# Clamping every second unit of scores on GpSimd in an audio tower (tokenizer, attention, routed experts)

### What is the reference?

```python
q, k, v = ...                       # 16 heads of size 16, from layernorm(h)
scores = einsum('bhqd,bhkd->bhqk', q, k) * hs ** (-0.5)
p = softplus(scores)
p = p * p
p = p * causal
attn = p / (sum(p, axis=-1, keepdims=True) + 1e-09)
out = einsum('bhqk,bhkd->bhqd', attn, v)
h = h + out @ w_proj.T + b_proj
...
logits = x_flat @ W_router.T + b_router        # x_flat = layernorm(h)
weights = softmax(logits); top 2 of 8 experts; each expert keeps its first `capacity` tokens
h = h + sum over kept experts: weight * (relu(x @ experts_inter[e]) @ experts_out[e])
```

### Which lines change?

Odd units (1, 3, 5, 7) are clamped by GpSimd, even ones by VectorE; there are two semaphores in place of one, and ScalarE's logarithm waits for the one of its unit. The lists of SyncE, GpSimd, ScalarE, VectorE and TensorE are new: the same steps, in another order and with other lags. GpSimd's `places` and `lists` of a pair come some iterations later than before. Before the last pair's `spread_rden`, TensorE runs 12 filler products in place of 26.

```diff
+                def clamp(n, w):                       # GpSimd
+
+                    pool.wait_ge(exp_done, n * UNITS + w + 1)
+                    pool.tensor_scalar(probs[w % RING], probs[w % RING], LN_MAX, None, ALU.min).then_inc(clamp_odd, 1)
+                    pool.wait_ge(clamp_odd, n * (UNITS // 2) + w // 2 + 1)
+
                 steps = [
-                    (0, lambda n: places(n)),
-                    (0, lambda n: lists(n, 0)),
-                    (0, lambda n: lists(n, 1)),
-                    (0, lambda n: lists(n, 2)),
+                    (4, lambda n: clamp(n, 7)),
+                    (7, lambda n: places(n)),
+                    (7, lambda n: lists(n, 0)),
+                    (3, lambda n: clamp(n, 1)),
+                    (7, lambda n: lists(n, 1)),
+                    (7, lambda n: lists(n, 2)),
+                    (3, lambda n: clamp(n, 3)),
+                    (3, lambda n: clamp(n, 5)),
                 ]
...
                 def loga(n, w):
-                    act.wait_ge(clamp_done, n * UNITS + w + 1)
+                    act.wait_ge(clamp_odd if w % 2 else clamp_even, n * (UNITS // 2) + w // 2 + 1)
                     act.activation(probs[w % RING], probs[w % RING], ACT.Ln, bias=1.0).then_inc(ln_done, 1)
...
                     dve.wait_ge(exp_done, n * UNITS + w + 1)
-                    dve.tensor_scalar(probs[w % RING], probs[w % RING], LN_MAX, None, ALU.min).then_inc(clamp_done, 1)
+                    dve.tensor_scalar(probs[w % RING], probs[w % RING], LN_MAX, None, ALU.min).then_inc(clamp_even, 1)
...
                         if g == 0 and n == PAIRS - 1:
                             pe.wait_ge(max_done, UNITS * PAIRS)
-                            for _ in range(26):
+                            for _ in range(12):
                                 pe.matmul(score[:, 0, 0:P], ident[:], ident[:], start=True, stop=True,
                                           skip_group_check=True)
```

More of the change, by code:

```diff
@@ L264, in audio_tower @@
             exp_done = sem("exp_done")
-            clamp_done = sem("clamp_done")
+            clamp_even = sem("clamp_even")
+            clamp_odd = sem("clamp_odd")
             ln_done = sem("ln_done")
@@ L412, in _ @@
                 steps = [
[L413 to L417, removed]
+                    (23, lambda n: move_rden(n)),
+                    (20, lambda n: stack(2 * n + 2)),
+                    (24, lambda n: store_tokens(n, tokens_pairs[n])),
+                    (19, lambda n: load_x(n)),
+                    (23, lambda n: store_h1(n, out_pairs[n])),
                 ]
@@ L638, in _ @@
                 steps = [
[L639 to L683, removed]
+                    (2, lambda n: take_tok(n, 1)),
+                    (4, lambda n: take_u(n, 1)),
+                    (4, lambda n: move_den(n)),
+                    (2, lambda n: guess(n, 0)),
+                    (3, lambda n: expo(n, 1)),
+                    (3, lambda n: take_v(n, 0)),
@@ new lines, in _ @@
+                    (3, lambda n: square(n, 0)),
+                    (3, lambda n: expo(n, 2)),
+                    (3, lambda n: loga(n, 1)),
+                    (3, lambda n: q_hi(n, 1)),
+                    (3, lambda n: take_v(n, 1)),
+                    (3, lambda n: loga(n, 2)),
+                    (3, lambda n: square(n, 1)),
+                    (3, lambda n: k_hi(n, 1)),
+                    (5, lambda n: x2t_copy(n, 0)),
+                    (1, lambda n: n and x_hi(n, 0)),
+                    (1, lambda n: n and x_hi(n, 1)),
@@ new lines, in _ @@
+                    (3, lambda n: expo(n, 3)),
+                    (2, lambda n: guess(n, 1)),
+                    (3, lambda n: square(n, 2)),
+                    (3, lambda n: loga(n, 3)),
+                    (3, lambda n: expo(n, 4)),
+                    (5, lambda n: x2t_copy(n, 1)),
+                    (2, lambda n: xt_hi(n, 0)),
+                    (2, lambda n: xt_hi(n, 1)),
+                    (3, lambda n: loga(n, 4)),
+                    (3, lambda n: square(n, 3)),
+                    (3, lambda n: expo(n, 5)),
@@ new lines, in _ @@
+                    (2, lambda n: q_hi(n, 0)),
+                    (3, lambda n: expo(n, 6)),
+                    (2, lambda n: k_hi(n, 0)),
+                    (3, lambda n: loga(n, 5)),
+                    (3, lambda n: square(n, 4)),
+                    (3, lambda n: take_u(n, 0)),
+                    (3, lambda n: loga(n, 6)),
+                    (3, lambda n: square(n, 5)),
+                    (3, lambda n: expo(n, 7)),
+                    (3, lambda n: loga(n, 7)),
+                    (5, lambda n: top_exps(n)),
@@ L684, in _ @@
+                    (3, lambda n: square(n, 6)),
+                    (2, lambda n: expo(n, 0)),
+                    (4, lambda n: guess2(n)),
+                    (3, lambda n: square(n, 7)),
+                    (1, lambda n: take_tok(n, 0)),
+                    (2, lambda n: loga(n, 0)),
                 ]
@@ L948, in _ @@
                 steps = [
[L949 to L986, removed]
+                    (5, lambda n: top_two(n)),
+                    (3, lambda n: soft(n, 6)),
+                    (1, lambda n: n and x_lo(n, 1)),
+                    (4, lambda n: residual(n)),
@@ new lines, in _ @@
+                    (3, lambda n: soft(n, 7)),
+                    (2, lambda n: clamp(n, 0)),
+                    (5, lambda n: weights(n)),
+                    (4, lambda n: norm2(n)),
+                    (2, lambda n: soft(n, 0)),
+                    (1, lambda n: front_a(n)),
+                    (1, lambda n: front_b(n)),
+                    (5, lambda n: read_ranks(n)),
+                    (3, lambda n: divide(n)),
+                    (2, lambda n: clamp(n, 2)),
+                    (2, lambda n: soft(n, 1)),
@@ new lines, in _ @@
+                    (2, lambda n: q_lo(n, 1)),
+                    (1, lambda n: front_c(n)),
+                    (2, lambda n: k_lo(n, 1)),
+                    (2, lambda n: soft(n, 2)),
+                    (3, lambda n: scale_heads(n, (0,))),
+                    (3, lambda n: scale_heads(n, (1,))),
+                    (3, lambda n: scale_heads(n, (2,))),
+                    (1, lambda n: front_d(n)),
+                    (2, lambda n: soft(n, 3)),
+                    (2, lambda n: clamp(n, 4)),
@@ L987, in _ @@
+                    (1, lambda n: xt_lo(n, 0)),
+                    (1, lambda n: xt_lo(n, 1)),
+                    (2, lambda n: soft(n, 4)),
+                    (3, lambda n: scale_heads(n, (3,))),
+                    (1, lambda n: q_lo(n, 0)),
+                    (2, lambda n: clamp(n, 6)),
+                    (1, lambda n: k_lo(n, 0)),
+                    (0, lambda n: n and x_lo(n, 0)),
+                    (2, lambda n: soft(n, 5)),
                 ]
@@ L1167, in _ @@
                 steps = [
[L1168 to L1194, removed]
-                    (10, lambda n: weigh(n, 4, v[n % 2])),
-                    (10, lambda n: weigh(n, 5, v[n % 2])),
@@ L1197, in _ @@
-                    (9, lambda n: scores(n, 0)),
-                    (8, lambda n: tok_tile(n, 0)),
-                    (8, lambda n: tok_tile(n, 1)),
-                    (8, lambda n: tok_tile(n, 2)),
-                    (9, lambda n: scores(n, 1)),
-                    (10, lambda n: weigh(n, 6, v[n % 2])),
-                    (10, lambda n: weigh(n, 7, v[n % 2])),
-                    (12, lambda n: ranks(n)),
-                    (9, lambda n: values(n, 0, 0)),
-                    (9, lambda n: values(n, 0, 1)),
@@ L1207, in _ @@
-                    (9, lambda n: scores(n, 2)),
+                    (4, lambda n: spread_rden(n, (0,))),
+                    (4, lambda n: spread_rden(n, (1,))),
+                    (3, lambda n: weigh(n, 0, v[n % 2])),
+                    (4, lambda n: spread_rden(n, (2,))),
+                    (3, lambda n: scores(n, 4)),
+                    (3, lambda n: weigh(n, 1, v[n % 2])),
+                    (5, lambda n: turn_x2(n, 1)),
+                    (3, lambda n: weigh(n, 2, v[n % 2])),
@@ new lines, in _ @@
+                    (2, lambda n: turn_x(n, 0)),
+                    (2, lambda n: turn_x(n, 1)),
+                    (3, lambda n: scores(n, 5)),
+                    (4, lambda n: spread_rden(n, (3,))),
+                    (2, lambda n: qk(n, 0, 0)),
+                    (3, lambda n: scores(n, 6)),
+                    (2, lambda n: qk(n, 0, 1)),
+                    (3, lambda n: weigh(n, 3, v[n % 2])),
+                    (4, lambda n: project(n, 0)),
+                    (5, lambda n: logits(n)),
@@ new lines, in _ @@
+                    (4, lambda n: project(n, 1)),
+                    (3, lambda n: weigh(n, 4, v[n % 2])),
+                    (3, lambda n: scores(n, 7)),
+                    (4, lambda n: project(n, 2)),
+                    (3, lambda n: weigh(n, 5, v[n % 2])),
+                    (2, lambda n: scores(n, 0)),
```

(16 more changed lines are left out.)

### Where does the old version spend its time?

One profiled execution on the slowest core, in us unless ns is written; L12 is line 12 of the kernel. 1 busy time (PEld: TensorE's weight loads), 2 busy tenths in 40 slices (PEclk: granted clock), 3 DMA queues, 4 the chain that ended last, 5 costly groups with the idle time before them and its releaser, 6 DMA issues. The chain is left out here.

```text
span 1118.7 us, 26047 instructions
## 1 busy us (share of the span) xinstructions
PE 994.7 (89%) x10528; PEld 879.8 (79%) x10528; DVE 749.9 (67%) x1960; ACT 603.8 (54%) x1062; POOL 400.3 (36%) x548
## 2 busy tenths in 40 slices
PE   2598999999999999999999887259999999999996
PEld 2577877887787788778878776249999999999996
DVE  4466899999999999999999754215454453454541
ACT  2267787778778877877787751114234142242330
POOL 6000004224412431342244214763554555445514
PEclk9679999999999999999999866569999999999998
DMA  6101222132323222221321013130423335235213
GB/s 165 46 24 26 63 61 57 44 72 42 66 50 71 48 52 65 61 58 44 72 41 32 17 20 106 25 100 13 103 35 107 39 111 125 32 115 111 51 14 35
DMA packets 77960, 67.77 MB, mean 61 GB/s; under 512 B 34671, under 2 KB 72728, under 8 KB 77680
## 3 DMA queue, kind: packets, MB, share of 16 engines
q1 hardware_dynamic: 58768, 52.87, 17.3%
q0 software_dynamic: 17408, 12.85, 8.8%
q10 hardware_dynamic: 1664, 0.38, 0.2%
HBM read 36.66 MB, written 20.01 MB: 51 GB/s over the span
## 5 line engine op out<-in xcount | busy, mean ns | idle before, releaser
L1290 POOL DMA_INDIRECT out<-y,lists x64 | 115.7, 1808 | 141.3 <-DVE y L1374 132.2
L1331 ACT ACTIVATE hh<-inner 128x468 fp32r<-128x468 f32 x128 | 71.8, 561 | 171.6 <-PE inner L1420 171.6
L478 POOL TENSOR_TENSOR seen<-seen,hot_b 124x8 f32<-124x8 f32 x48 | 9.9, 207 | 400.2 <-DVE hot_b L940 397.6
L507 POOL DMA_INDIRECT table<-entry,place_i x96 | 129.9, 1353 | 39.1 <-issue 25.5
L1434 PE MATMUL rows<-w2l,hh 128*117 128x256 f32 x512 | 143.7, 281 | 0.0
L1365 DVE SCALAR_TENSOR_TENSOR hl<-inner,hh 128x468 fp32r<-128x468 f32 x128 | 82.7, 646 | 86.9 <-ACT hh L1331 86.9
L1137 PE MATMUL score<-qm,kh 32*128 32x116 f32 (+2 forms) x1536 | 135.1, 279 | 4.3 <-DVE probs_all L854 3.0
L600 ACT ACTIVATE probs_all<-score 128x744 f32<-128x744 f32 x128 | 100.9, 788 | 67.9 <-PE score L1142 66.8
L1137 PEld LDWEIGHTS score<-qm,kh 32*128 32x128 f32 (+1 forms) x1536 | 104.2, 174 | 28.2 <-issue 14.4
L854 DVE SCALAR_TENSOR_TENSOR probs_all<-score,probs_all 128x744 f32<-128x744 f32 x128 | 118.4, 926 | 5.9 <-ACT probs_all L605 5.4
L1002 PE MATMUL work<-mel_wa,xa 120*124 120x256 f32 (+1 forms) x384 | 97.8, 294 | 22.0 <-DMA xb<-xa 22.0
(11 more groups left out here) (186 smaller groups left out, 2711.7 us busy)
## 6 DMA issues: line engine op xcount, KB each, us to landing
probs_all<-in_w_in SPq DMA_DIRECT2D x8, 1024.0 KB, 5.2
xraw<-in_w_out SPq DMA_DIRECT2D x8, 1024.0 KB, 7.9
out<-h SPq DMA_DIRECT2D x16, 372.0 KB
tokens<-xn SPq DMA_DIRECT2D x16, 372.0 KB
xa<-xa SPq DMA_DIRECT2D x16, 310.6 KB
xb<-xa SPq DMA_DIRECT2D x16, 310.6 KB
xraw<-in_x SPq DMA_DIRECT2D x16, 233.8 KB, 3.9
xraw<-in_x SPq DMA_DIRECT2D x16, 232.5 KB, 3.5
```

The lines of the kernel that those rows point to most:

```text
L507: pool.indirect_dma_start(out=table_dram[:, :], out_offset=bass.IndirectOffsetOnAxis(ap=place_i[n % 2][:T, c, k:k + 1], axis=0), in_=entry ...
L1290: pool.indirect_dma_start(out=out[:, :], out_offset=bass.IndirectOffsetOnAxis(ap=lists_sb[b][:S, s, 0:1].bitcast(U32), axis=0), in_=y[:S, ...
L1331: act.activation(hh[a][:, t, :], inner[t % 4][:, 0:HALF], ACT.Relu).then_inc(inner_hi, 1)
```

### How long did it take before?

| | before |
|---|---|
| median of 3 runs | 1118.98 us |
| profiled execution, its time | 1120.39 us |
| its span | 1118.7 us |
| TensorE busy | 994.7 us, 89% |
| VectorE busy | 749.9 us, 67% |
| ScalarE busy | 603.8 us, 54% |
| GpSimd busy | 400.3 us, 36% |

### Faster or slower?

The kernel now needs 2.6% more time.

The kernel after takes 1145.54 us (median of 4 runs, 1144.36 to 1147.22), the kernel before beside it 1119.26 us: ratio 1.0257, interval 1.0221 to 1.0294. It is slower by 26 us. The profiled execution has a span of 1143.7 us, 25.0 more than before.

A forecast was written before the change was run, and what follows sets the result against it. The prediction took TensorE to bound the attention stage, with VectorE close behind. From 1118.98 us it took 15 us for the steady pairs and 2 us for the drain, near 1102 us, range 1086 to 1122.

The forecast's parts named there:

- What bounds the kernel: Attention stage: TensorE first, VectorE close behind; of some 1.75 us TensorE idle time a period, about 1.0 would close.
- The price of a clamp: On GpSimd: each clamp costs more than 0.65 us, by its memset of 2304 columns in 2.02 us; estimate 0.8 to 1.4 us.
- Sharing with VectorE: Four clamps leaving VectorE take 2.2 us off each period, about 36 to 33.6 us; port sharing only in the opposite case.
- the counter-case: Attention stage: GpSimd clamps, slowed further by port sharing, stall the exponential-to-logarithm chain about 1 us a pair; 1133 us, slower 0.17.
- What a late clamp sets off: Exponential-to-logarithm chain: slow GpSimd clamps would stall it by about 1 us a pair, giving 1133 us.
- The queue on GpSimd: GpSimd has room, but a clamp may stand behind its six indirect DMAs of 1.34 us each.
- The new lists: Steady pairs: with VectorE slack, new lists close about 1.0 of 1.75 us; 14 or 15 pairs give about 15 us.
- The drain and the experts: Drain: 2 us of gain, with fillers cut from 26 to 12, bounded at 2 to 3 us; expert stage: none.

### Why was the prediction wrong?

The main cause of the 26 us: an odd unit's clamp takes 2.07 to 2.15 us on GpSimd against 0.56 us on VectorE, and the new lists cannot hide it. ScalarE gets the unit late, VectorE is slowed beside the clamp, and TensorE, waiting for both, loses its full clock in ten of eleven periods. With the clamp cut to 8 of its 744 columns (0.25 us) and nothing else changed, the kernel took 1097.88 us, ratio 0.9814, in place of 1.0257. A point below is 0.01 of this ratio to the kernel before.

- **What bounds the kernel.** The prediction put TensorE first and VectorE close behind, with 1.75 us a pair to be won. That held: with the short clamp, which leaves the other 736 columns unclamped, a period went from 38.50 to 37.57 us, nearly the 1.0 us that was forecast.
- **The price of a clamp: the step that failed.** The prediction bounded it from below by a memset of 2304 columns in 2.02 us and estimated 0.8 to 1.4 us. The bound of 0.65 us held but was three times too low; a memset only writes, while a clamp reads and writes (that this makes the difference was not tested). From 372 to 744 columns the time rises from 1.133 to 2.065 us, 2.5 ns a column, against 0.88 for the memset. With half the columns clamped in 1.16 us, inside the estimate, the kernel took 1108.86 us, ratio 0.9915: a gain of 0.9% where 1.5% was forecast, and inside the predicted range. The Trainium skill, "GPSIMD Engine Reference", section 4.1, calls one-input work on GpSimd "roughly line-rate" beside VectorE. Here the trace disagrees: 2.07 against 0.55 us for the same 744 columns.
- **Sharing with VectorE: a term put at nothing.** The sum took 2.2 us a pair off VectorE's load; port sharing stood only in the counter-case, which named the right chain (slow clamps, port sharing, a late logarithm), with 0.17 for slower, but priced it too low. With the hand-over short but the same 2.07 us spent on a spare tile, the kernel took 1116.21 us, 1.9 points above the short clamp alone, and VectorE was busy for 388.0 us in eleven periods in place of 372.3. In the kernel after, 24.5 us of clamps left VectorE in eleven periods and its busy time fell by only 3.2 us, 0.3 a pair. The Trainium skill, "GPSIMD Engine Reference", section 8, says that GpSimd shares its SBUF interfaces with VectorE and contends with instructions that have two SBUF inputs or run in a 2-port mode. The trace agrees in part: the two-input `rb`, a short step of the layer norm, started 0.29 us into a clamp, took 0.53 us in place of 0.16 us, but the two-input `rc` and `rstd`, later in the same clamp, took 0.16 us.
- **What a late clamp sets off: a step left out.** The counter-case priced a stall at 1 us a pair, 1133 us; a period really grew by 2.24 us, and the granted clock had no term. TensorE waited over 1.1 us in each period and, 8 us later, twice 0.6 us close together; behind that its granted clock fell to 0.50 (1.2 GHz) for 3 to 7 us, in ten of eleven periods. Its busy time in eleven periods rose from 402.1 to 419.5 us for the same work. With eight filler products a pair in the gaps the clock stayed at 1.00 and the time was 1126.43 us, 2.1 points less.
- **The queue on GpSimd.** That a clamp would stand behind indirect DMAs was a worry without ground: before 62 of its 64 clamps GpSimd stood idle until ScalarE's exponential was done.
- **The new lists.** Alone, with every clamp on VectorE, they took 1108.59 us, ratio 0.9896. The prediction gave them no price of their own. The old lists with the odd clamps on GpSimd took 1126.94 us, ratio 1.0047. Neither half loses much; together they make 1.0257: the new order gains with quick hand-overs and loses with slow ones.
- **The drain and the experts.** 2 us of gain were forecast in the drain and none in the experts; the stretch that ends with the drain gained 2.9 us and the experts 0.4.

Open is how the late hand-over and the slowed VectorE divide the clock's part between them, and which of TensorE's waits bring the clock down.

### What carries over to other kernels?

Before work moves to another engine, take its time there from an instruction of the same kind, with reads and writes, on that engine; a memset of the same width gave 0.65 us where a clamp took 2.07. Count also what the moved work does to the engine that it left: here VectorE kept most of its load. Where the receiving instruction hands over to a full pipeline, its length counts as latency, and if it opens gaps on TensorE, the clock can double the loss, as it did here (2.1 of 4.4 points). When lists are laid out anew together with a move, time the lists without the move: here they were the gain and the move was the loss.

### What did the runs show of the hardware?

- GpSimd's one-input min on fp32 costs 0.25 us for 8 columns, 1.16 us for 372 and 2.07 us for 744, through the whole attention stage: about 2.5 ns a column, while VectorE needs 0.55 us for 744.
- Such a pass lengthens two-input instructions of VectorE that start early in it. The layer norm's short steps `rb`, `rc` and `rstd` on 3 columns take 0.16 us alone. `rstd` took 0.78 us when started 0.04 us into a clamp of 744 columns, `rb` 0.53 us at 0.29 us, and in the run with the spare tile `rc` 0.65 us at 0.17 us: all three ended about 0.82 us after the clamp's start. Started 0.85 us or more into a clamp, `rc` and `rstd` took 0.16 us, while the one-input `ve`, started 1.64 us into a spare clamp, ended with it (0.44 us in place of 0.17).
- The granted clock fell after a piece of 2 us in which TensorE was busy for 0.84 us, though neither wait in it was over 0.7 us. Such a piece alone does not decide it: with the 8-column clamp TensorE was busy for 0.49 of 2 us beside a single wait of 1.5 us, and the clock stayed at 1.00. In the old lists with clamps on GpSimd TensorE idled 28.1 us in eleven periods (429.74 less 401.68), about as long as in after (28.7 us), and the clock stayed at 1.00: so the sum of the waits does not decide it either.
